# Joining two gelus of a chunk, with VectorE's second half waiting for GpSimd, in a banded-attention and MLP block

## The chip, the cores and the metric

The kernel runs on one core of a Trainium2 chip. The core has five engines that work side by side, each through its own queue in order: TensorE (PE in the profile; its weight loads are PEld), VectorE (DVE), ScalarE (ACT), GpSimd (POOL), and SyncE (SP), which here only issues DMAs. The metric is the device time of one execution in microseconds, as the median of several runs. The engines meet through semaphores: an instruction waits until a counter has reached a value, and raises another when it is done.

## The reference

For 16 sequences of 512 positions and 128 features, a block of attention over displacement differences and a gated MLP, each followed by a residual and a layer norm:

```python
disp = (x @ W_disp)          # 16 heads x 16 numbers
strain = disp[t - lag'] - disp[t]            # for 64 lags
bond_act   = gelu(strain @ W_strain + rel_emb @ W_pos)
damage_act = gelu(strain @ W_dmg + b_dmg)
logits = bond_act @ W_bond - 10 * sigmoid(damage_act @ W_dmg_out + b_dmg_out)
weights = softmax(logits over the 64 lags)
x = layernorm(x + (weights x windows of x @ W_val) @ W_cproj)
h = silu(x @ w1) * (x @ w2);  h = gelu(h @ h1);  h = gelu(h @ h2)
x = layernorm(x + h @ w3)
```

The two gelus of the attention are by far the largest part: for each position, head and lag, 16 numbers of each kind. Strain is linear in the projections, so the kernel folds W_strain and W_dmg into W_disp, projects once, and takes differences of projections at two positions.

## The kernel before, in words

**Chunks.** A batch (one sequence) has 32 chunks, c = 4g + v. A chunk holds two lags (8g + v and 8g + v + 4) for both halves of the heads, so up to 4 rows of 512 positions on 128 partitions, of width T - 8g; chunk 0 has only its second lag. Each chunk exists twice: the bond kind (BOND) and the damage kind (DMG).

**Who makes a chunk.** The projections of a batch stand in `pair` (SBUF), the damage ones with their bias also in `dsub`, and the bond ones of the current batch in the PSUM tile PA. VectorE writes the bond chunk into the ring `zv` in two instructions, one for each lag (L596). GpSimd writes the whole damage chunk into the ring `zp` in one instruction (L507): a difference of `pair` at the lag and of `dsub`. For v = 0 and g > 0 it takes, in place of `dsub`, `dshift`, a copy that stands 2 elements later and is fetched by a DMA (L417); for v = 3 its two operands change places, and the gelu gets a scale of -1. Each ring has 4 places.

**Who uses it.** ScalarE works one gelu over the damage chunk, then one over the bond chunk, in place (L822). TensorE contracts each (L947): eight matmul records 32 columns wide, four column groups side by side, into LD (damage) or LB (bond). When a chunk is contracted (`g_used`), its place in the ring is free. After the fourth chunk of a g, ScalarE takes a tanh of LD (L827) and VectorE combines it with LB into the logits (L629).

**The order of all other work.** The kernel is written as a pipeline over batches. An iteration goes through 32 slots, a chunk each; a slot has two positions, 64 in all. While batch b's chunks go through, batch b-1 is in the rest of its attention, and b-2 and b-3 in the MLP. Tables written out by hand (`PE_MLP`, `PE_MLP_SECOND`, `PE_ATT`, `PE_BLOCK`, `PE_PROJ` for TensorE, `ACT_AT`, `DVE_AT`, `POOL_AT`) say at which position each piece is put: V1 + 20 is position 20 of the next iteration. An engine does, in slot k, its chunk work and behind it the pieces of positions 2k and 2k + 1: on TensorE the damage contraction, pieces of 2k, the bond contraction, pieces of 2k + 1; on VectorE the first half of the chunk, pieces of 2k, the second half, pieces of 2k + 1. `BANK` says which of four PSUM banks a piece uses, and the counts for waits follow from the tables.

The pieces: `maxT`, `maxTT`, `maxB` (maximum of the logits over lags, through a DMA and transposes, then broadcast; L963 to L979), the subtraction (L662), the exponential (`exp`, L837, with a table load before and after it), transposes of the weights (`ev0a` to `ev3b`, L990), their copies out of PSUM (L672) and DMAs to a scratch buffer in DRAM and back as a band (L367, L378), eight banded products ("blocks", L1014), `normalise` (L678), `cproj` (L1022), residual and norm (L704 to L695), then `yT`, gate and up (L1037), h1 and h2 (L1050, in two parts each), `mlpout` (L1062), the last norm and the store (L388). ScalarE also copies the transposed maximum (L832) and the transposed y (L841) out of PSUM. `project` (L904) makes the next batch's projections: two through bank PD, which VectorE empties into `pair` (L570) and `dsub` (L574), and two into PA, emptied by L605 with a factor of -1.

**The beginning.** SP issues ten loads one behind the other, then the MLP weights; constants follow; the first projections take PD twice, the second after VectorE is done with the first.

## Time and profile before

| what | value |
|---|---|
| median of 2 runs | 2183.21 us (2182.89 to 2183.53) |
| the profiled execution's own time | 2181.3 us |
| its span in the profile | 2179.6 us |
| mean granted TensorE clock | 0.986 of full |
| TensorE busy | 2040.2 us, 94% |
| ScalarE busy | 2011.6 us, 92% |
| GpSimd busy | 1905.6 us, 87% |
| VectorE busy | 1828.5 us, 84% |

The span runs from the first to the last instruction. A share of the span is an average over a beginning in which the pipeline fills, thirteen periods that look alike, and an end without chunks. In a row of a group of instructions, the first number behind the bar is the time that the group was busy, the second the mean of one in ns, and what follows the second bar is the engine's idle time in front of them with what ended it. Ends of matmuls are modelled; their starts are records.

### The profile page before, as it was taken

Reading aid. Unit: us, or ns where it says so; the run is one execution under the profiler, and the core shown is the slowest. Engines: PE = TensorE matmul, PEld = TensorE weight load, DVE = VectorE, ACT = ScalarE, POOL = GpSimd, SP = SyncE. Lnnn points to the kernel's source line nnn. Section 1 sums busy time; section 2 is a strip of 40 time slices with the busy share of each in tenths; the row PEclk is TensorE's granted clock in tenths of the full one; section 3 lists DMA queues with packets and bytes.
Section 4 is the critical chain, followed back from the end, with each engine's and each line's share of the span. In section 5 each row is a group of like instructions: output and inputs, shape, how many; then the busy total and the mean of one; then the engine's idle time right before and its main releaser. Section 6 shows DMA issues by size and latency. Waiting matters only on the chain.

```text
span 2179.6 us, 47206 instructions
## 1 busy us (share of the span) xinstructions
PE 2040.2 (94%) x20438; PEld 849.8 (39%) x20438; DVE 1828.5 (84%) x2349; ACT 2011.6 (92%) x1428; POOL 1905.6 (87%) x600
## 2 busy tenths in 40 slices
PE   5667779999999999999999999999999999999887
PEld 1113234343434444343444434343443434344453
DVE  6787888989989898998989899898989889898521
ACT  5999999999999999999999999999999999999211
POOL 7999999999999999999999999999999999999000
PEclk9999999999999999999999999999999999999998
DMA  4002514152332516142251514224152523315250
GB/s 184 1 25 38 104 30 91 46 101 56 67 75 40 93 40 107 50 83 65 39 98 31 108 50 83 69 45 102 30 94 49 93 64 57 81 35 98 52 100 10
DMA packets 561359, 146.32 MB, mean 67 GB/s; under 512 B 531072, under 2 KB 548608, under 8 KB 560640
## 3 DMA queue, kind: packets, MB, share of 16 engines
q1 hardware_dynamic: 561152, 143.30, 32.6%
q8 instruction: 162, 2.65, 0.5%
q14 instruction: 45, 0.37, 0.1%
HBM read 88.15 MB, written 46.73 MB: 62 GB/s over the span
## 4 chain that ended last, share of the span: by engine, by line
PE 50%; ACT 34%; POOL 5%; DVE 5%; issue 4%; DMA 2%; SPq 0%; POOLq 0%; DVEq 0%
ACT zv L822 16%; ACT zp L822 14%; PE W L1050 12%; PE LB L947 11%; PE LD L947 10%; POOL zp L507 5%; PE W L1014 4%; PE W L1062 3%; PE W L1037 3%; PE W L990 2%; PE PD L990 2%; ACT hid L851 2%; DVE zv L596 1%; PE PD L904 1%; PE PA L904 1%
## 5 line engine op out<-in xcount | busy, mean ns | idle before, releaser
L596 DVE SCALAR_TENSOR_TENSOR zv<-pair,relR,PA 128x992 f32<-128x992 f32 (+7 forms) x1008 | 1187.1, 1214 | 24.0 <-PE LB L947 22.5
L507 POOL TENSOR_TENSOR zp<-dsub,pair 128x2016 f32<-128x2016 f32 (+8 forms) x272 | 984.5, 3638 | 67.0 <-DVE dsub L574 38.1
L822 ACT ACTIVATE zp<-zp 128x1856 f32<-128x1856 f32 (+8 forms) x512 | 916.2, 1789 | 14.1 <-POOL zp L507 13.3
L822 ACT ACTIVATE zv<-zv 128x1856 f32<-128x1856 f32 (+8 forms) x512 | 915.5, 1788 | 0.1
L947 PE MATMUL LD<-zp,ctr 128*32 128x496 f32 (+7 forms) x4032 | 520.5, 580 | 38.5 <-ACT th L827 20.0
L947 PE MATMUL LB<-zv,ctr 128*32 128x496 f32 (+7 forms) x4032 | 522.5, 581 | 23.5 <-ACT zv L822 20.6
L507 POOL TENSOR_TENSOR zp<-pair,dsub 128x2048 f32<-128x2048 f32 (+7 forms) x128 | 475.8, 3717 | 12.3 <-PE LD L947 12.3
L507 POOL TENSOR_TENSOR zp<-dshift,pair 128x2032 f32<-128x2032 f32 (+6 forms) x112 | 414.8, 3703 | 29.6 <-PE LD L947 28.6
L1050 PE MATMUL W<-hid,h1t 128*128 128x512 f32 x512 | 248.0, 614 | 1.2 <-ACT hid L851 0.7
L1050 PE MATMUL W<-hid,h2t 128*128 128x512 f32 x512 | 242.6, 610 | 0.0
L947 PEld LDWEIGHTS LD<-zp,ctr 128*32 128x32 f32 x4032 | 113.1, 110 | 292.3 <-issue 184.8
L947 PEld LDWEIGHTS LB<-zv,ctr 128*32 128x32 f32 x4032 | 99.7, 109 | 267.8 <-issue 147.5
L629 DVE SCALAR_TENSOR_TENSOR logit<-th,LB 128x512 f32<-128x512 f32 x128 | 87.7, 685 | 104.7 <-PE LB L947 72.0
L1050 PEld LDWEIGHTS W<-hid,h2t 128*128 128x128 f32 x512 | 92.1, 191 | 144.3 <-issue 133.4
L1050 PEld LDWEIGHTS W<-hid,h1t 128*128 128x128 f32 x512 | 88.7, 190 | 149.3 <-issue 145.9
L851 ACT ACTIVATE hid<-W 128x512 f32<-128x512 f32 x128 | 74.8, 585 | 77.3 <-PE W L1050 76.3
L512 POOL TENSOR_TENSOR ve<-mv,epst 128x4 f32<-128x4 f32 x32 | 6.4, 199 | 156.1 <-DVE mv L690 156.1
L1014 PEld LDWEIGHTS W<-band,vpad 128*32 128x32 f32 x4096 | 71.6, 110 | 71.1 <-issue 67.6
L827 ACT ACTIVATE th<-LD,bcol 128x512 f32<-128x512 f32 (+7 forms) x128 | 83.9, 655 | 6.1 <-PE LD L947 6.1
L990 PE MATMUL W<-perm,logit 128*128 128x128 f32 x512 | 72.3, 286 | 16.9 <-ACT logit L837 11.5
L1014 PE MATMUL W<-band,vpad 128*32 128x64 f32 x4096 | 81.6, 220 | 4.4 <-DMA band<-band_scratch 4.4
L662 DVE TENSOR_TENSOR logit<-logit,PD 128x512 f32<-128x512 f32 (+7 forms) x128 | 77.9, 652 | 8.9 <-PE PD L979 8.6
(114 smaller groups left out, 1788.6 us busy)
## 6 DMA issues: line engine op xcount, KB each, us to landing
band<-band_scratch SPq DMA_DIRECT2D x128, 512.0 KB, 4.7
band_scratch<-ev SPq DMA_DIRECT2D x128, 256.0 KB, 3.7
dshift<-dsub SPq DMA_DIRECT2D x16, 512.0 KB, 4.3
band_scratch<-logit SPq DMA_DIRECT2D x4, 1152.0 KB, 13.1
shift_buf<-gmax SPq DMA_DIRECT2D x32, 130.0 KB, 2.4
xTp<-in_xT SPq DMA_DIRECT2D x16, 256.0 KB, 4.6
xTv<-shift_buf SPq DMA_DIRECT2D x16, 256.0 KB, 3.4
xTv<-in_xT SPq DMA_DIRECT2D x16, 256.0 KB, 2.6
```

Of the source, the lines that this page charges most:

```text
L507: pool.tensor_tensor(o, first_in, second_in, ALU.subtract).then_inc(zp_ready, 1)
L596: ins = dve.scalar_tensor_tensor(out=z[:, i, :, 0:w], in0=pair_at(par, BOND, lag, [[T, 2], [1, w]]), scalar=relR[:, 63 - lag:64 - lag], in ...
L629: dve.scalar_tensor_tensor(out=logit[buf][:, T * g:T * g + T], in0=th[:, :], scalar=-5.0, in1=LB[:, :], op0=ALU.mult, op1=ALU.add).then_in ...
L662: ins = dve.tensor_tensor(lv[:, g, 0:w], lv[:, g, 0:w], W[BANK["maxB"]][:, 8 * g:], ALU.subtract)
L822: act.activation(z, z, ACT.Gelu, bias=0.0, scale=sign).then_inc(g_ready, 1)
L827: act.activation(th[:, 0:T - 8 * g], LD[:, 0:T - 8 * g], ACT.Tanh, bias=bcol[:, 0:1], scale=0.5).then_inc(tanh_done, 1)
L851: act.activation(dst[:, ob, :], W[BANK[name]][:, :], ACT.Gelu, bias=0.0).then_inc(w_free[BANK[name]], 1)
L947: mm = pe.matmul(bank[32 * q:32 * q + 32, 0:w], ctr[:, kind, v, :], src, start=(c % 4 == 0), stop=(c % 4 == 3))
L990: mm = pe.matmul(w[:, P * g:P * g + P], logit[buf][:, c0:c0 + P], perm[:, :], start=True, stop=True)
L1014: mm = pe.matmul(w[32 * q:32 * q + 32, t], lhs, band[:, k % 2, 4 * q + h, :], start=(h == 0), stop=(h == 3))
L1037: done(name, pe.matmul(w[:, :], wt[:, P * hb:P * hb + P], yT[:, :], start=True, stop=True))
L1050: mm = pe.matmul(w[:, :], wt[:, kb, P * ob:P * ob + P], src[:, kb, :], start=(kb == 0), stop=(kb == KB - 1))
```

## The change

One gelu for each chunk: the two rings become one, `zz`, whose places hold the bond and the damage part side by side, and ScalarE works one activation over both, with a scale of -1, where it worked two. It waits for VectorE's counter alone; VectorE's second half of a chunk waits for GpSimd's chunk. So that one sign serves both, all differences are "later minus now": VectorE subtracts twice, `pair` keeps the bond projections unnegated, and GpSimd's operands stand in one order for all v; `dshift` serves v = 0 and v = 1. The copies of the transposed maximum and of yT move from ScalarE to VectorE. Five of the ten first loads move to ScalarE's queue, and batch 0's second projection uses bank LB. All tables are new.

```diff
 PE_MLP = {
-    "yT": V2 + 23, "gate0": V2 + 24, "up0": V2 + 24, "gate1": V2 + 26, "up1": V2 + 26, "gate2": V2 + 32,
-    "up2": V2 + 32, "gate3": V2 + 36, "up3": V2 + 36, "h1_0": V2 + 42, "h1_1": V2 + 46, "h1_2": V2 + 51,
-    "h1_3": V2 + 58, "h2_0": V2 + 63, "h2_1": V3 + 7, "h2_2": V3 + 12, "h2_3": V3 + 15, "mlpout": V3 + 18,
+    "yT": V2 + 20, "gate0": V2 + 23, "up0": V2 + 23, "gate1": V2 + 30, "up1": V2 + 30, "gate2": V2 + 32,
+    "up2": V2 + 32, "gate3": V2 + 40, "up3": V2 + 40, "h1_0": V2 + 50, "h1_1": V2 + 57, "h1_2": V2 + 63,
+    "h1_3": V3 + 1, "h2_0": V3 + 7, "h2_1": V3 + 8, "h2_2": V3 + 11, "h2_3": V3 + 17, "mlpout": V3 + 19,
...
 PE_ATT = {
-    "cproj": V2 + 13, "maxT": V1 + 10, "maxTT": V1 + 12, "maxB": V1 + 13, "val0": V1 + 28, "ev0a": V1 + 21,
+    "cproj": V1 + 61, "maxT": V1 + 8, "maxTT": V1 + 12, "maxB": V1 + 15, "val0": V1 + 19, "ev0a": V1 + 21,
...
-PE_BLOCK = [V1 + 38, V1 + 39, V1 + 43, V1 + 46, V1 + 57, V1 + 60, V2 + 7, V2 + 7]
-PE_PROJ = [-STEP + 38, -STEP + 52, -STEP + 58, -STEP + 59]
+PE_BLOCK = [V1 + 37, V1 + 39, V1 + 41, V1 + 43, V1 + 46, V1 + 47, V1 + 53, V1 + 55]
+PE_PROJ = [-STEP + 34, -STEP + 43, -STEP + 59, -STEP + 59]
...
 DVE_AT = {
...
-    "group_max": [V1 + 5, V1 + 5, V1 + 5, V1 + 5, V1 + 6, V1 + 7, V1 + 8, V1 + 9], "lag_max": V1 + 16,
-    "subtract": [V1 + 20, V1 + 20, V1 + 20, V1 + 20, V1 + 22, V1 + 23, V1 + 23, V1 + 24],
-    "evict_a": [V1 + 27, V1 + 32, V1 + 34, V1 + 40], "evict_b": [V1 + 29, V1 + 33, V1 + 38, V1 + 40],
+    "group_max": [V1 + 6, V1 + 6, V1 + 8, V1 + 8, V1 + 9, V1 + 9, V1 + 9, V1 + 9], "lag_max": V1 + 15,
+    "subtract": [V1 + 22, V1 + 22, V1 + 23, V1 + 23, V1 + 23, V1 + 25, V1 + 25, V1 + 25],
+    "evict_a": [V1 + 27, V1 + 31, V1 + 35, V1 + 38], "evict_b": [V1 + 31, V1 + 35, V1 + 38, V1 + 41],
...
-        zv = sb("zv", [P, ZV_RING, 2048])
-        zp = sb("zp", [P, ZP_RING, 2048])
+        zz = sb("zz", [P, RING, 2, 2048])
...
-                    if v == 0 and g > 0:
+                    if v < 2 and g > 0:
                         pool.wait_ge(dshift_in, 16 * (it + 1))
                         near = dshift[:, 2:2 + run]
...
-                    first_in, second_in = (later, now) if v == 3 else (now, later)
-                    pool.tensor_tensor(o, first_in, second_in, ALU.subtract).then_inc(zp_ready, 1)
+                    pool.tensor_tensor(o, later, now, ALU.subtract).then_inc(zp_ready, 1)
...
+                    if i == 1:
+                        dve.wait_ge(zp_ready, NCH * it + c + 1)
                     lag = 8 * g + v + 4 * i
                     ins = dve.scalar_tensor_tensor(out=z[:, i, :, 0:w], in0=pair_at(par, BOND, lag, [[T, 2], [1, w]]),
                                                    scalar=relR[:, 63 - lag:64 - lag], in1=PA[:, :, 0:w],
-                                                   op0=ALU.add, op1=ALU.add)
+                                                   op0=ALU.subtract, op1=ALU.subtract)
...
+                def copy_max(b):
+                    ready(b, "maxTT")
+                    dve.tensor_copy(maxrow[:, 0:T], W[BANK["maxTT"]][0:H, :]).then_inc(w_free[BANK["maxTT"]], 1)
...
+                def y_transposed(b):
+                    ready(b, "yT")
+                    dve.tensor_copy(yT, W[BANK["yT"]][:, :]).then_inc(w_free[BANK["yT"]], 1)
...
-                def gelu(kind, c):
-                    ring, size, made = ((zv, ZV_RING, zv_ready), (zp, ZP_RING, zp_ready))[kind]
-                    act.wait_ge(made, NCH * it + c + 1)
-                    z = slot_rows(ring, c, size, c)
-                    sign = -1.0 if kind == DMG and c % 4 == 3 else 1.0
-                    act.activation(z, z, ACT.Gelu, bias=0.0, scale=sign).then_inc(g_ready, 1)
+                def gelu(c):
+                    g, v, w, first = chunk_parts(c)
+                    act.wait_ge(zv_ready, NCH * it + c + 1)
+                    z = zz[:, c % RING, :, 2 * T * first:].rearrange("p k (s t) -> p k s t", t=T)[:, :, :, 0:w]
+                    act.activation(z, z, ACT.Gelu, bias=0.0, scale=-1.0).then_inc(g_ready, 1)
...
                 if i == 1:
-                    pe.wait_ge(dsub_ready, 2 * b + 1)
+                    if b == 0:
+                        bank = LB[:, :]
+                    else:
+                        pe.wait_ge(dsub_ready, 2 * b + 1)
...
-                    pe.wait_ge(g_ready, NACT * it + n + 1)
+                    pe.wait_ge(g_ready, NCH * it + c + 1)
```

## Rows read from the trace of the kernel before

**Rows 1.** The page, busy time and share of the span by engine.

```profile
PE 2040.2 (94%) x20438; PEld 849.8 (39%) x20438; DVE 1828.5 (84%) x2349; ACT 2011.6 (92%) x1428; POOL 1905.6 (87%) x600
```

**Rows 2.** Timeline: GpSimd's and ScalarE's first chunks (start, length, engine, line, shape).

```profile
137.50 9.96 POOL L507 TENSOR_TENSOR zp<-dsub,pair 128x1024 f32<-128x1024 f32 x3
...
257.04 9.93 POOL L507 TENSOR_TENSOR zp<-dsub,pair 128x1024 f32<-128x1024 f32 x3
...
380.85 9.91 POOL L507 TENSOR_TENSOR zp<-dsub,pair 128x1024 f32<-128x1024 f32 x3 [1.98 <-DVE dsub L574]
...
386.54 1.05 ACT L822 ACTIVATE zp<-zp 128x1024 f32<-128x1024 f32 x1
...
1895.03 1.05 ACT L822 ACTIVATE zp<-zp 128x1024 f32<-128x1024 f32 x1
```

**Rows 3.** Timeline of the beginning (idle time before, and its releaser, in brackets).

```profile
7.72 0.94 DVE L545 COPY zp<-zp 16x128 f32<-16x128 f32 x1 [1.78 <-DMA boraw<-in_b_dmg_out]
...
16.78 2.08 PE L904 MATMUL PD<-xTp,wpair 128*128 128x512 f32 x2 [1.51 <-DVE dsub L574]
...
20.40 9.89 POOL L507 TENSOR_TENSOR zp<-dsub,pair 128x1024 f32<-128x1024 f32 x3 [11.81 <-DVE dsub L574]
```

**Rows 4.** Windows: length, busy PE, PEld, DVE, ACT, POOL, clock, DMA share, GB/s.

```profile
150.00:270.00 120.00, 89.62 (x1028) 33.63 (x1024) 98.17 (x107) 118.98 (x77) 116.79 (x33) 0.94 0.36 69
261.00:386.70 125.70, 108.59 (x1208) 44.02 (x1204) 109.32 (x131) 123.68 (x86) 119.49 (x35) 0.96 0.33 66
...
1015.08:1140.78 125.70, 124.92 (x1292) 52.57 (x1284) 113.27 (x146) 125.27 (x91) 118.70 (x37) 1.00 0.35 68
```

**Rows 5.** Timeline of TensorE in one period: contractions and what follows.

```profile
1036.73 1.05 PE L947 MATMUL LB<-zv,ctr 128*32 128x504 f32 x8
1037.60 1.03 PE L947 MATMUL LD<-zp,ctr 128*32 128x504 f32 x8
1038.56 0.66 PE L963 MATMUL PD<-ident,xTv 128*128 128x128 f32 x4
...
1093.54 1.01 PE L947 MATMUL LB<-zv,ctr 128*32 128x480 f32 x8
1094.37 0.99 PE L947 MATMUL LD<-zp,ctr 128*32 128x480 f32 x8
```

**Rows 6.** Pieces of the chain that ended last (start, length, engine, tile, line).

```profile
1036.73 1.78 ACT zp L822
1038.52 1.77 ACT zv L822
...
1093.61 0.94 PE LB L947 x8
```

**Rows 7.** Groups of ScalarE's instructions, shapes apart.

```profile
L822 ACT ACTIVATE zp<-zp 128x2016 f32<-128x2016 f32 x64 | 120.3, 1880 | 1.1 <-POOL zp L507 1.1
...
L837 ACT ACTIVATE logit<-logit 128x4096 f32<-128x4096 f32 x16 | 57.9, 3621 | 0.2
...
L841 ACT ACTIVATE hid<-W 128x512 f32<-128x512 f32 x16 | 9.4, 586 | 7.8 <-PE W L1029 7.8
```

**Rows 8.** Groups of VectorE's instructions in one period, 1015.08 to 1140.78.

```profile
L596 DVE SCALAR_TENSOR_TENSOR zv<-pair,relR,PA 128x1024 f32<-128x1024 f32 (+7 forms) x64 | 75.6, 1215 | 1.5 <-PE LB L947 1.4
...
L662 DVE TENSOR_TENSOR logit<-logit,PD 128x512 f32<-128x512 f32 (+7 forms) x8 | 4.9, 651 | 0.0
```

**Rows 9.** Groups of GpSimd's instructions, shapes apart.

```profile
L507 POOL TENSOR_TENSOR zp<-dsub,pair 128x2032 f32<-128x2032 f32 x32 | 120.6, 3790 | 0.0
...
L507 POOL TENSOR_TENSOR zp<-dshift,pair 128x2032 f32<-128x2032 f32 x16 | 60.7, 3791 | 1.0 <-DMA dshift<-dsub 1.0
...
L507 POOL TENSOR_TENSOR zp<-dsub,pair 128x1024 f32<-128x1024 f32 x16 | 37.9, 2371 | 38.1 <-DVE dsub L574 38.1
```

**Rows 10.** Timeline of TensorE in the tail: h1_0 and block 2.

```profile
2079.45 3.70 PE L1050 MATMUL W<-hid,h1t 128*128 128x512 f32 x8
2084.53 0.66 PE L1014 MATMUL W<-band,vpad 128*32 128x64 f32 x32 [1.39 <-DMA band<-band_scratch]
```

More of the change, by code:

```diff
@@ L52 @@
 NACT = len(ACT_ORDER)
-ZV_RING, ZP_RING = 4, 4
+RING = 4
 STEP = 2 * NSLOT
@@ L569, in copy_projection @@
                 dve.wait_ge(proj_ready, 4 * b + i + 1)
[L570 removed]
+                bank = LB if b == 0 and i == 1 else PD
+                dve.tensor_copy(pair_row(buf, DMG, 1 - i), bank[:, :]).then_inc(d_copied, 1)
             def copy_d(b, buf, i):
[L574 removed]
+                bank = LB if b == 0 and i == 1 else PD
+                dve.tensor_scalar(dsub[buf][:, 1 - i, :], bank[:, :], cols[:, 2:3], None, ALU.add).then_inc(dsub_ready, 1)
             for i in range(2):
@@ L874, in body, with load @@
                     if exists(it, 0):
-                        gelu(DMG, k)
+                        gelu(k)
                     others(2 * k)
-                    if exists(it, 0):
-                        for c in bonds_of(k):
-                            gelu(BOND, c)
                     others(2 * k + 1)
+            def load(dst, src):
+                act.dma_start(dst, src).then_inc(setup_in, 16)
+            load(boraw[:, :], b_dmg_out.rearrange("(a b) -> a b", b=1).partition_broadcast(P).rearrange("p a b -> p (a b)"))
+            load(wvec[:, 3:19], W_strain)
+            load(wvec[:, 19:35], W_dmg)
+            load(wposr[:, :], W_pos)
+            load(relt[:, :], relT)
             act.wait_ge(pool_const, POOL_CONSTS)
```

83 lines of the change are left out of this document (31 added, 52 removed), and 8 rows, old and new, of the table BANK.

## The prediction

> **What bounds the kernel now.** I read the busy shares first. TensorE is busy for 94% of the span, ScalarE 92%, GpSimd 87%, VectorE 84% [rows 1]: no engine stands out, and a share over the span hides a beginning and an end in which only some engines work. So I cut the span at the kernel's own period. GpSimd's first chunk of a batch (the only one of 1024 elements) starts at 137.50, 257.04 and 380.85, ScalarE's first gelu of a batch at 386.54 and 1895.03 [rows 2]. The steps are 119.5 and 123.8 us at first, and (1895.03 - 386.54) / 12 = 125.7 us from then on. So the profiled run is: 20.4 us until GpSimd's first chunk [rows 3], 117.1 us for batch 0, 119.5, 123.8, thirteen periods of 125.7 (to about 2021), and a tail of about 159 without gelus, 2179.6 in all; its own time is 2181.3, and the median of the runs 2183.2, 1.9 above it. I work out differences and add them to the median.
>
> One period by engine [rows 4]: TensorE 124.92 of 125.70, ScalarE 125.27, GpSimd 118.70, VectorE 113.27. Two engines are full at once. Since the ends of matmuls are modelled, I check TensorE by starts. In a stretch that the chain of waits gives to ScalarE (near 1037), a contraction 504 wide starts 0.87 before the next; in one that it gives to TensorE (near 1094), one 480 wide starts 0.83 before the next [rows 5, 6]. That is 1.73 ns a column in both: TensorE works at the same pace when ScalarE is said to be the limit.
>
> The Trainium skill (Perfetto Trace Analysis, Identifying the Most-Contended Engine) holds that matmul busy time is a poor measure of how near TensorE is to its limit, and points to the busy share of weight loads instead. That share is 39% [rows 1], so by the rule TensorE would have room, and the rule makes the first rival below. The equal spacing of starts speaks against it here.
>
> **The change part by part.**
>
> *One gelu instead of two.* A 2016-wide gelu lasts 1880 ns, the one 4096-wide activation (the exponential) 3621 [rows 7]: (3621 - 1880) / 2080 = 0.837 ns an element. But the gain of a join is not the whole fixed part of 1880 - 1687 = 193 ns: two neighbouring 2016-wide gelus follow each other at 1.79 [rows 6], so 0.09 of it already overlaps, and 0.10 is left. Thirty-two joins a period save 32 x 0.10 = 3.2 us of ScalarE; the ends are 0 and 32 x 0.193 = 6.2.
>
> *Two copies leave ScalarE.* The transposed-max copy lasts as long as the other (586 ns for the yT copy [rows 7]); with the same 0.1 overlap, about 0.95 a period. ScalarE's period: 125.27 - 3.2 - 0.95 = 121.1. VectorE's instructions of that width that read PSUM, the subtractions, last 651 ns [rows 8]; two copies of 0.6 each after overlap make 113.27 + 1.2 = 114.5. Cover for them: VectorE has 11 us of room in a period.
>
> *The new wait.* VectorE's second half of chunk c waits for GpSimd's chunk c. Behind it on VectorE stand all its other pieces, and ScalarE's whole chunk waits for VectorE. From TensorE's release of chunk c-4 to its next need of chunk c runs: GpSimd 3.8, VectorE's half 1.2, the joined gelu 3.5, and TensorE's contraction 0.85, some 9.5 us with the steps between. Four slots of the period give 4 x 125.7 / 32 = 15.7. So 6 us of slack on average, where the DMG ring had about 9 (its gelu was half as long and did not wait for VectorE). I price this wait at nothing in the likeliest case, because TensorE stays the last to finish; its other end is a rival.
>
> *GpSimd's operand order, and the shifted copy for v = 1 too.* Chunks from the shifted and the plain copy last the same, 3791 and 3790 ns at 2032; chunk 0 is slow, 2371 for 1024 [rows 9], 2.32 ns an element against 1.87. It is the only one whose two operands start a multiple of 4 elements apart. Taking second minus first operand modulo 4, all other chunks now have 1 or 2 (v = 3 through its swapped order, v = 0 through the shift of 2). The new order gives 2, 1, 2, 1 for v = 0 to 3 and chunk 0 again 0, but chunk 1 (g = 0, where the shifted copy isn't used) gets 3, which no chunk had. I take chunk 0's rate for it: 0.45 x 2048 = +0.9 us a batch on GpSimd, covered in the steady period (118.70 + 0.9 < 124.7), paid in the first batches; the other end is 0. For the rest I take 0; their other end, all 23 chunks with a new order (v = 0, 1, 2) at chunk 0's rate, is 21 us a period, and I give that 2 in 100. The load of the shifted copy now waits on SP for one chunk more (v = 1 of the last g); six chunks still pass before its first use, so it stays hidden.
>
> *TensorE's work.* No matmul comes or goes. A piece 128 columns wide between contractions costs more than its columns (the contraction before such a piece, 1037.60 to 1038.56, takes 0.96 instead of 0.87 [rows 5]). So I counted the positions of a period that hold such pieces, in the old tables and the new: 29 and 29. TensorE's floor therefore stays. Its own waits sum to about 1 us a period (0.78 idle [rows 4] and a little hidden under modelled ends), so the floor is 124.7. Now that ScalarE has 4 us to spare, most but not all of that can go: I take 125.0, 0.7 less a period, 13 x 0.7 = -9.1. Ends: -1.0 a period (-13) and, for a few new waits of the placements (block 2 moves from 43 to 41 while its last eviction moves from 40 to 41), +1.0 (+13).
>
> *First batches.* Batch 0 is GpSimd's: 117.1 us, its plain sum of chunks; +0.9 for chunk 1. In the second, ScalarE is busy 118.98 of 120 [rows 4]; without 4 us of work GpSimd's 117.2 + 0.9 takes over: 119.5 - 118.1, -1.4. In the third ScalarE has 123.68 of 125.7 and TensorE only 108.6; new limit about 120.3: -3.5. Ends for all three: +1 and -7.
>
> *Beginning.* VectorE sits 1.78 idle for the last of ten loads, issued one after the other, and TensorE's second projection 1.51 for VectorE's use of PD [rows 3]. Five loads move to ScalarE's queue and that projection goes to LB: -3.0 (ends 0 and -3.3). SP's queue is shorter by five issues; ScalarE's table load behind its five issues is not needed until long after.
>
> *Tail.* With no gelus, TensorE's order meets DMA. Before, all of h1_0 (3.70 us) lies between blocks 1 and 2 and hides most of the band read; 1.39 idle is left [rows 10]. Now only gate 3 (about 1.9) lies there, and h1_0 follows block 5; blocks 2 to 5 wait for reads in a row. I estimate 3.70 - 1.9 = 1.8 lost at block 2, some 4 at blocks 3 to 5, and 1 won because half of h2_2 moves in front of the maximum's broadcast: +5. Ends -3 and +12. The earlier cproj changes nothing: the same h2 work of the batch before still stands in front of the last yT.
>
> **Sum:** -3.0 + 0.9 - 1.4 - 3.5 - 9.1 + 5 = -11.1; 2183.2 - 11.1 = 2172.1, say **2172 us**, 0.5% faster.
>
> **The rivals.**
>
> *TensorE has room after all.* Then the period falls to ScalarE's 121.1 (GpSimd's 118.70 + 0.9 lies below), about 121.5 with a little friction: 13 x -4.2 = -55, with -2.0 from the other terms 2126. For it: busy ends are modelled, and weight loads fill only 52.57 of a period [rows 4]. The Trainium skill's rule above points the same way. Against it: the pace of starts, the same in both stretches. Chance 0.06.
>
> *VectorE starves ScalarE (slower).* Place: the bunches of VectorE's other pieces, eight maxima at positions 6 to 9 and eight subtractions at 22 to 25, 0.65 each [rows 8], 5.2 a bunch. Until now, up to four finished bond chunks could carry ScalarE over them; now VectorE can't be ahead of GpSimd. VectorE's difference work is 75.6 a period [rows 8], GpSimd's chunks 117.2, so 41.6 is all that GpSimd's pace leaves VectorE for 113.27 - 75.6 + 1.2 = 38.9 of other work: enough only if it is spread. If both bunches are exposed, ScalarE's period is 121.1 + 10.4 = 131.5, +5.8 x 13 = +75, 2183.2 - 2.0 + 75 = 2256. It decides from 4.6 us of exposure (then ScalarE is back at 125.7) and passes 2% from about 8.1. For it: the last producer of each chunk is now the one engine with the unevenest load. Against it: 6 us slack in the ring, and in the old period VectorE was only a chunk or two ahead anyway. The full form has 0.10, with GpSimd's slow order (0.02) 0.12; a mild form (2187 to 2226) 0.12.
>
> *The joined gelu saves nothing.* If the fixed part was already hidden, ScalarE keeps 125.27 - 0.95 = 124.3, beside TensorE's 124.7 the period is about 125.4, and little is won early: -3 + 0.9 - 0.5 - 1 - 4 + 5 = -2.6, 2181. Against it: the one 4096-wide activation is 0.14 shorter than two of 2016, though longer by 64 elements. Chance 0.08.
>
> **How the numbers follow.** The likeliest case has 0.62 and its own range 2158 to 2190. To hold 8 in 10 I leave out the first rival (0.06) and the full second one (0.12), and take the mild one in: 2152 to 2215. By 2% either way, about what a measurement of this kernel can tell from no change: faster 0.06, the same 0.82, slower 0.12.
>
> **What would show it.** Right: a steady period of 124.7 to 125.3, TensorE busy in all but half a microsecond of it, ScalarE near 121 and idle for the first time (for VectorE), the chain almost wholly on TensorE; GpSimd's chunks still 3.8; batch 0 at 118; the tail some 5 longer with idle time before blocks 2 to 5. Wrong: TensorE idle for ScalarE several microseconds a period, with ScalarE waiting for VectorE just after positions 9 and 25 (second rival); a period near 121 (first); a gelu of 4096 that takes 3.8 (third).

## The result, and the profile after

The changed kernel takes 2229.4 us (2228.51 to 2230.23), the kernel before 2183.2: a ratio of 1.0212, with a 95% interval of 1.0182 to 1.0241. The interval takes in 2%, so whether it is slower by more or by less than that can't be said; that it is slower is clear. The forecast was 2172, so the sign was wrong and the time lies above the range. The profiled execution took 2230.2, its span is 2228.5, 48.9 longer than before.

The page's busy times, the row that answers to [rows 1]:

```profile
PE 2057.1 (92%) x20438; PEld 860.5 (39%) x20438; DVE 1851.0 (83%) x2381; ACT 1958.4 (88%) x884; POOL 1920.0 (86%) x600
```

ScalarE lost 53 us of work, and the span grew by 49. TensorE's busy time grew by 17 with the same matmuls, the rest is waiting. The timeline has marks that cut the span into the same stretches in both kernels: GpSimd's first chunk [rows 3], and the exponential, one a batch, at the same position in both tables. In the changed kernel:

```profile
15.95 2.34 POOL L493 TENSOR_TENSOR zz<-pair,dsub 128x1024 f32<-128x1024 f32 x1 [7.37 <-DVE dsub L562]
```

```profile
186.32 3.62 ACT L832 ACTIVATE logit<-logit 128x4096 f32<-128x4096 f32 x1 [0.83 <-DVE logit L654]
...
306.84 3.62 ACT L832 ACTIVATE logit<-logit 128x4096 f32<-128x4096 f32 x1 [0.20 <-DVE logit L654]
...
437.20 3.62 ACT L832 ACTIVATE logit<-logit 128x4096 f32<-128x4096 f32 x1
...
566.09 3.62 ACT L832 ACTIVATE logit<-logit 128x4096 f32<-128x4096 f32 x1
...
1984.04 3.62 ACT L832 ACTIVATE logit<-logit 128x4096 f32<-128x4096 f32 x1
```

and in the kernel before (the first two are 186.24 and 306.00):

```profile
433.52 3.62 ACT L837 ACTIVATE logit<-logit 128x4096 f32<-128x4096 f32 x1
...
559.24 3.62 ACT L837 ACTIVATE logit<-logit 128x4096 f32<-128x4096 f32 x1
...
1942.02 3.62 ACT L837 ACTIVATE logit<-logit 128x4096 f32<-128x4096 f32 x1
```

| stretch | before | after | difference |
|---|---|---|---|
| start to GpSimd's first chunk | 20.40 | 15.95 | -4.45 |
| to the 1st exponential | 165.84 | 170.37 | +4.53 |
| to the 2nd | 119.76 | 120.52 | +0.76 |
| to the 3rd | 127.52 | 130.36 | +2.84 |
| to the 4th | 125.72 | 128.89 | +3.17 |
| eleven periods | 11 x 125.71 | 11 x 128.90 | +35.2 |
| to the end | 237.58 | 244.46 | +6.9 |

Most of it (38 of 49 us) is the period: +3.2, where 0.7 less was forecast. One period by engine (windows, columns as in [rows 4]):

```profile
1467.89:1596.99 129.10, 125.87 (x1278) 52.68 (x1278) 114.45 (x147) 121.93 (x55) 119.67 (x36) 1.00 0.35 66
```

ScalarE 121.93 (forecast 121.1), VectorE 114.45 (114.5), GpSimd 119.67 (119.6): the work of these three came out within 0.8 us of what was worked out. A gelu of 4032 elements lasts 3558 ns, 202 less than two of 2016 [rows 7]; what the join takes off ScalarE in a period, the overlap of neighbours left out, is 2.6 us (by the run with two gelus below), where 3.2 was forecast. GpSimd's chunk 1, with the operand offset that no chunk had before, lasts 4520 ns:

```profile
L821 ACT ACTIVATE zz<-zz 128x4032 f32<-128x4032 f32 x64 | 226.1, 3558 | 7.6 <-DVE zz L585 7.3
```

```profile
L493 POOL TENSOR_TENSOR zz<-pair,dsub 128x2048 f32<-128x2048 f32 x1 | 4.5, 4520 | 0.0
```

What did not come out is TensorE: 125.87 busy in place of 124.92, and idle 3.2 in place of 0.8. The waits of TensorE over 1160 us (9.0 periods; us in total, times, longest), after and then before (9.2 periods):

```profile
PE W L1008 <- issue: 7.4, 8, 1.3
PE LD L941 <- ACT zz L821: 5.7, 18, 0.4
PE W L1031 <- DVE hid L714: 4.7, 6, 0.8
PE LD L941 <- ACT th L826: 4.1, 9, 0.5
PE W L1008 <- DMA band<-band_scratch: 1.9, 3, 0.9
```

```profile
PE W L1062 <- ACT hid L851: 3.9, 9, 0.4
PE W L990 <- DVE ev L672: 1.7, 9, 0.2
PE W L1037 <- ACT hid L841: 1.5, 9, 0.2
```

Read the two lists side by side: three kinds of short waits became five, each under 0.9 us a period; with three smaller ones, not shown, they are 26.4 us in all, against 7.1: 2.9 a period, before 0.8. There is no one new wait to point at. They are: "issue" (TensorE in the middle of a block, with nothing that it waits for), the joined gelu and a tanh (behind the exponential), VectorE's emptying of a gate bank, and the band read. ScalarE in the same period, around the exponential:

```profile
1455.44 3.51 ACT L821 ACTIVATE zz<-zz 128x3968 f32<-128x3968 f32 x1
1462.58 0.60 ACT L842 ACTIVATE hid<-W 128x512 f32<-128x512 f32 x1 [3.63 <-PE W L1044]
1463.07 3.51 ACT L821 ACTIVATE zz<-zz 128x3968 f32<-128x3968 f32 x1
1466.59 1.28 ACT L832 ACT_TABLE_LOAD   x1
1467.89 3.62 ACT L832 ACTIVATE logit<-logit 128x4096 f32<-128x4096 f32 x1
1471.52 1.28 ACT L821 ACT_TABLE_LOAD   x1
```

First ScalarE stands 3.63 for a hidden-layer product of TensorE, and right behind it spends 6.2 on the exponential and its table loads. TensorE then runs dry three times (0.46, 0.36, 0.28) until 1487. Each engine waits for the other in the same 30 us. Whether this is what costs the time is tried below.

### The profile page after: what moved, and what is told of

Read it like the earlier page. It is cut to its first block, busy times and chain, and to the rows that moved or that the text cites. A ratio compares the mean times of both kernels' runs of the same rounds, so it can differ in the third digit from the quotient of the medians.

```text
span 2228.5 us, 46821 instructions
## 1 busy us (share of the span) xinstructions
PE 2057.1 (92%) x20438; PEld 860.5 (39%) x20438; DVE 1851.0 (83%) x2381; ACT 1958.4 (88%) x884; POOL 1920.0 (86%) x600
## 4 chain that ended last, share of the span: by engine, by line
PE 57%; ACT 17%; POOL 12%; DVE 6%; issue 5%; DMA 4%; SPq 0%; POOLq 0%; DVEq 0%
PE W L1044 20%; ACT zz L821 12%; POOL zz L493 12%; PE LD L941 11%; PE LB L941 11%; PE W L1008 3%; PE W L1031 3%; DVE zz L585 3%; DMA band<-band_scratch 2%; PE PD L973 2%; ACT logit L832 2%; PE PA L899 1%; PE W L984 1%; PE PD L899 1%; ACT L821 1%
## 5 line engine op out<-in xcount | busy, mean ns | idle before, releaser
L821 ACT ACTIVATE zz<-zz 128x3712 f32<-128x3712 f32 (+8 forms) x512 | 1707.9, 3381 | 31.0 <-DVE zz L585 29.1
L585 DVE SCALAR_TENSOR_TENSOR zz<-pair,relR,PA 128x992 f32<-128x992 f32 (+7 forms) x1008 | 1189.5, 1215 | 72.2 <-POOL zz L493 63.2
L493 POOL TENSOR_TENSOR zz<-pair,dsub 128x2048 f32<-128x2048 f32 (+8 forms) x288 | 1055.4, 3693 | 17.0 <-PE LD L941 8.9
L493 POOL TENSOR_TENSOR zz<-pair,dshift 128x2032 f32<-128x2032 f32 (+6 forms) x224 | 827.3, 3703 | 79.5 <-PE LD L941 77.2
L941 PE MATMUL LD<-zz,ctr 128*32 128x496 f32 (+7 forms) x4032 | 530.1, 586 | 64.1 <-ACT zz L821 37.5
L941 PE MATMUL LB<-zz,ctr 128*32 128x496 f32 (+7 forms) x4032 | 527.2, 585 | 8.2 <-DVE logit L617 8.2
L941 PEld LDWEIGHTS LD<-zz,ctr 128*32 128x32 f32 x4032 | 102.1, 110 | 320.7 <-issue 145.7
L941 PEld LDWEIGHTS LB<-zz,ctr 128*32 128x32 f32 x4032 | 114.0, 111 | 237.7 <-issue 182.4
L1008 PE MATMUL W<-band,ones 128*32 128x64 f32 x4096 | 86.6, 223 | 7.5 <-issue 7.5
L1031 PE MATMUL W<-hid,w1t 128*128 128x512 f32 x128 | 73.8, 659 | 14.1 <-DVE hid L714 8.7
```

The source lines that it names most:

```text
L493: pool.tensor_tensor(o, later, now, ALU.subtract).then_inc(zp_ready, 1)
L585: ins = dve.scalar_tensor_tensor(out=z[:, i, :, 0:w], in0=pair_at(par, BOND, lag, [[T, 2], [1, w]]), scalar=relR[:, 63 - lag:64 - lag], in ...
L821: act.activation(z, z, ACT.Gelu, bias=0.0, scale=-1.0).then_inc(g_ready, 1)
L941: mm = pe.matmul(bank[32 * q:32 * q + 32, 0:w], ctr[:, kind, v, :], src, start=(c % 4 == 0), stop=(c % 4 == 3))
L1008: mm = pe.matmul(w[32 * q:32 * q + 32, t], lhs, band[:, k % 2, 4 * q + h, :], start=(h == 0), stop=(h == 3))
L1031: done(name, pe.matmul(w[:, :], wt[:, P * hb:P * hb + P], yT[:, :], start=True, stop=True))
```

## The experiments

The question was which of three things costs the 3.2 us a period: the join with its longer hold on a ring place, the new wait, or the new places. All times are compared with the kernel before on the same chip (2180 to 2182); the period is the mean spacing of exponentials in the steady part of the profiled run (over the ten periods from the fourth exponential on, in the changed kernel 566.09 to 1855.64, it is 128.96; over eleven, 128.90).

| kernel | us | ratio (95%) | period |
|---|---|---|---|
| before | 2180 to 2183 | 1 | 125.7 |
| changed kernel | 2229.4 | 1.0212 (1.0182 to 1.0241) | 129.0 |
| join alone | 2308.3 | 1.0575 (1.0558 to 1.0593) | 134.4 |
| old places, copies on VectorE, two gelus | 2271.0 | 1.0400 (1.0366 to 1.0434) | 131.4 |
| the same, joined | 2387.4 | 1.0948 (1.0932 to 1.0965) | 139.9 |
| the same, joined, ScalarE waits for both | 2362.6 | 1.0829 (1.0811 to 1.0847) | 139.3 |
| new places, two gelus, copies on ScalarE | 2282.3 | 1.0464 (1.0447 to 1.0482) | 132.9 |
| new places, two gelus, copies on VectorE | 2233.6 | 1.0238 (1.0223 to 1.0254) | 129.6 |
| new places, joined, ScalarE waits for both | 2227.5 | 1.0216 (1.0200 to 1.0231) | 129.0 |

### Parts of the change alone

*The join at the old places.* All tables and GpSimd's places as before; the two copies stay on VectorE, at positions chosen for this run (first ScalarE's table, then VectorE's):

```diff
-    "tanh": [8, 19, 24, 33, 40, 48, 56, V1 + 1], "copy_max": V1 + 15, "exp": V1 + 23, "yT": V2 + 25,
+    "tanh": [8, 19, 24, 33, 40, 48, 56, V1 + 1], "exp": V1 + 23,
...
-    "values": [V1 + 34, V1 + 58],
+    "values": [V1 + 34, V1 + 58], "copy_max": V1 + 17, "yT": V2 + 27,
```

> The joined gelu with its waits, but every piece at its old place (the two copies on VectorE at positions 17 and 27). If the join costs the time (VectorE behind GpSimd, ScalarE behind both, one ring), the steady period stays near 128.6 us and the time near 2220 or above. If the new places cost it, the period is 125.0 to 125.7 and the time 2175 to 2185.

This took 2387.4 us. *The new places without the join* (the kernel before with the new tables, its two copies on ScalarE at V1 + 15 and V2 + 24):

> Two gelus and two rings as before, but every piece at its new place (the two copies on ScalarE at positions 15 and 24). If the new places cost the time, the period is 128 to 129 us and the time 2220 to 2235. If the join costs it, the period is near 125.7, and with the 10 us that the tail has lost the time is near 2193.

This took 2282.3 us, more than either theory gave. So both halves are slower than the whole, as is to be expected if the places were laid out for the join. But the first run also had the copies moved. So the same with two gelus, and without VectorE's wait for GpSimd:

```diff
-                    act.wait_ge(zv_ready, NCH * it + c + 1)
-                    z = zz[:, c % RING, :, 2 * T * first:].rearrange("p k (s t) -> p k s t", t=T)[:, :, :, 0:w]
-                    act.activation(z, z, ACT.Gelu, bias=0.0, scale=-1.0).then_inc(g_ready, 1)
+                    for kind, made in ((DMG, zp_ready), (BOND, zv_ready)):
+                        act.wait_ge(made, NCH * it + c + 1)
+                        z = zz[:, c % RING, kind, 2 * T * first:].rearrange("p (s t) -> p s t", t=T)[:, :, 0:w]
+                        act.activation(z, z, ACT.Gelu, bias=0.0, scale=-1.0).then_inc(g_ready, 1)
```

> The old places with everything of the change but the join: the ring of pairs, the operand order, the copies on VectorE, the new beginning; two gelus for each chunk, the damage one waiting for GpSimd, the bond one for VectorE, no wait of VectorE for GpSimd. Theory J (the join costs the 206 us that the joined gelu took more at the old places): 2170 to 2195. Rival (the copies on VectorE at these places, or GpSimd's new operand order, cost it): above 2250.

This took 2271.0 us: the rival had a point, since 90 us of that loss come without any join. The join and its wait make the other 116 or so. TensorE there waits 2.0 a period at `cproj` for VectorE's normalise and 1.6 at a gate for a norm of VectorE (18.0 and 14.3 us in 1160), which has the two copies in its queue now; what the operand order adds to this was not tried by itself. To be free of it, the join alone: every place and both copies as before.

> The kernel before with the join alone: the ring of pairs, one gelu a chunk, VectorE's second half waiting for GpSimd, the operand order and the beginning that come with it; every place as before, both copies on ScalarE at their old places. The old places with two gelus and the copies on VectorE took 2271, with the joined gelu 2363 to 2387. Theory J (a joined chunk holds its place longer, 14.7 us a round, and the old order of pieces lets no more than 15.7 pass): 2260 to 2330. Rival (the join is harmless, and only the copies on VectorE broke the old order): 2170 to 2195.

This took 2308.3 us: the join alone, with the operand order and the beginning that come with it, costs 126 us. Where, by the waits of TensorE (1160 us, 8.6 periods) and of the others (583.83 to 1121.97, four periods):

```profile
PE LD L942 <- ACT zz L810: 37.4, 18, 3.0
PE W L1057 <- ACT hid L839: 16.4, 8, 2.0
PE W L985 <- DVE ev L661: 5.2, 9, 0.6
```

```profile
POOL zz L494 <- PE LD L942: 48.4, 25, 3.8
...
ACT zz L810 <- DVE zz L586: 30.0, 20, 2.6
...
DVE zz L586 <- PE LB L942: 25.2, 20, 2.7
...
DVE zz L586 <- POOL zz L494: 12.0, 13, 1.3
```

Read it as a circle: TensorE waits for the gelu (4.3 a period), the gelu for VectorE (7.5), VectorE for a place that TensorE frees (6.3), and GpSimd for the same place (12.1; in the kernel before 4.7). VectorE's wait for GpSimd is the smallest of them, 3.0.

*The new wait undone*, at the new places and at the old ones (with the copies on VectorE):

```diff
-                    if i == 1:
-                        dve.wait_ge(zp_ready, NCH * it + c + 1)
...
+                    act.wait_ge(zp_ready, NCH * it + c + 1)
                     act.wait_ge(zv_ready, NCH * it + c + 1)
```

> The changed kernel, but ScalarE waits for GpSimd and VectorE itself, and VectorE's second half no longer waits for GpSimd. VectorE then can run ahead of GpSimd again. If VectorE's wait is what costs, the period falls from 128.6 to about 126 and the time to about 2195. If it costs nothing by itself (VectorE idles 63 us for GpSimd in the whole run, 1.9 in a steady period), the time stays within 6 us of 2229.

> The joined gelu at the old places, as in the run that took 2387, but ScalarE waits for GpSimd's and VectorE's counters itself, and VectorE's second half doesn't wait for GpSimd, so VectorE may run ahead of GpSimd by as many places as the ring has. In that run ScalarE waited 220 us for VectorE. Theory V (VectorE's wait for GpSimd takes away VectorE's head start, and its bunches of other pieces then starve ScalarE): below 2300. Rival (one gelu for both kinds costs it, whoever waits): 2365 to 2400.

These took 2227.5 and 2362.6 us. At the new places nothing can be told of a cost of the wait (the intervals of the two ratios overlap almost whole). At the old ones its undoing takes 25 of 206 us back, 13 of them before the fourth exponential (581.63 in place of 594.95), and the period is 139.3 where it was 139.9. Whoever waits, a joined gelu can't begin until both kinds are there: VectorE's wait is not the main cause.

*Two gelus at the new places*, copies on VectorE: the edit as above in the changed kernel, without VectorE's wait.

> The changed kernel with its ring, places, copies and operand order, but again two gelus for each chunk: the damage one waits for GpSimd, the bond one for VectorE, and VectorE's second half doesn't wait for GpSimd. ScalarE has 3.2 us a period more to do (122.0 + 3.2 = 125.2), and TensorE can begin the damage contraction after half of the gelu work. Theory J (the join itself costs at these places): below 2220. Theory Q (the new places cost, and the join only pays for part of it): 2235 to 2285, the period at least 129.5, as ScalarE has less to spare.

This took 2233.6 us, below the 2235 of theory Q by little, and far from J. One period there (the fourth busy time is ScalarE's):

```profile
1342.15:1472.11 129.96, 126.68 (x1279) 52.86 (x1278) 114.36 (x147) 124.50 (x88) 119.67 (x36) 1.00 0.34 66
```

The mean period is 129.6: 2.6 us of work taken off ScalarE by the join bring 0.7. At the new places the join is worth 4 us, which can't be told from nothing by the two intervals (1.0212 and 1.0238 in the table), and at the old ones it costs 126. Without it the new places cost 52 us with the copies on VectorE, 102 with them on ScalarE.

*The beginning alone*, in the kernel before:

> The kernel before with the beginning of the changed one (five loads on ScalarE's queue, batch 0's second projection through LB) and nothing else. The changed kernel's first GpSimd chunk starts 4.45 earlier; if that time is kept to the end: 2176 to 2179. If the pipeline gives it back in the first batches: 2180 to 2183.

This took 2180.2 us, a ratio of 0.9992 (0.9983 to 1.0001). GpSimd's first chunk starts at 15.96, the first, second and third exponential come 2.1 earlier, the last 2.3, and in the whole time nothing that can be told from no change is left.

### How much slack a ring place gives

The prediction had 6 us of slack: 15.7 us for four places, less 9.5 for the work in a round. A ring of three measures it, in the changed kernel (`RING = 3`, the index counted over all chunks) and, for the damage kind, in the kernel before:

```diff
-RING = 4
+RING = 3
...
-                            src = zz[:, c % RING, kind, T * s:T * s + w]
+                            src = zz[:, (NCH * it + c) % RING, kind, T * s:T * s + w]
```

> The changed kernel with a ring of three places in place of four. From TensorE's release of a place to its next use run some 9.5 us (GpSimd 3.8, VectorE's half 1.2, the gelu 3.5, the contraction 0.9); three places give 3 x 129.0 / 32 = 12.1 us, four give 16.1. Theory A (the ring's slack is what the bursts of the other engines use up, so that a place is worth much): a period of 133 or more, 2290 or more. Rival (the ring has slack to spare, as the prediction had it, and the waits come from the places of single pieces): a period below 130, 2229 to 2245.

> The kernel before with three places in place of four in the damage ring (the bond ring keeps four). The changed kernel lost 433 us with three places, so one round there takes some 14.7 us (3 x 157 / 32) and the four places leave 1.4. Theory L (the join made the round longer, since a place is held by GpSimd, VectorE's half and a gelu of 3.5 one after the other; before, GpSimd 3.8, a gelu of 1.9 and a contraction of 0.9 leave room): below 2330. Rival (the order of pieces on the engines made the round as long before): 2400 or more.

These took 2662.0 us (1.2205, 1.2186 to 1.2224) and 2332.2 us (1.0688, 1.0672 to 1.0703; theory L had less than 2330). One period of each:

```profile
1287.03:1444.18 157.15, 132.41 (x1276) 54.19 (x1276) 116.29 (x148) 124.13 (x55) 120.07 (x36) 0.97 0.29 55
```

```profile
1132.82:1269.34 136.52, 129.38 (x1278) 55.59 (x1277) 113.76 (x145) 126.11 (x89) 118.85 (x36) 0.96 0.32 63
```

By the prediction's reckoning three places give 12.1 us at the period of 129.0, more than the 9.5 of work in a round, so three places should have cost the changed kernel nothing; they cost 433 us. If the ring were the limit at every chunk, a round would take 3 x 157.15 / 32 = 14.7 us with the joined gelu, and 3 x 136.5 / 32 = 12.8 before. These are estimates, and upper ends: in these periods GpSimd waits for a place at 20 and at 7 of 32 chunks. Four places at the old pace give 15.7, so by them the slack was 2.9 or more and is 1.0 or more with the join. The work in a round is 9.5; the rest, up to five us, would be the time that a chunk stands behind other pieces in the queue of each engine that it passes, which no run separates. (The granted clock is 0.97 and 0.96 in these rows, which makes the rounds a little long.)

### 4 us a period less on one engine at a time

Each engine's share of the chunk work, cut by 4 us a period in the changed kernel: GpSimd's and VectorE's differences and the gelus narrower, or the contractions of the second to fourth chunk of each g (the diff in the order GpSimd, VectorE, ScalarE, TensorE; each line is a kernel of its own).

```diff
-                    run = 2 * T - 8 * g
+                    run = 2 * T - 8 * g - (0 if it == 0 and c < 5 else 34)
...
+                    w = w if it == 0 and c < 5 else w - 28
...
+                    w = w - 18
...
+                    w = w if c % 4 == 0 else w - 48
```

> The changed kernel, with each of GpSimd's chunks 68 elements narrower (34 in each of its two rows; the first five chunks of all stay whole), so that a part of the damage differences is left out: 32 x 68 x 1.87 ns = 4.0 us a period less on GpSimd, nothing less on any other engine. Its period is 128.6 against 125.8 of TensorE's busy time. Theory A (the chain goes round through the ring: a late place makes GpSimd late, GpSimd makes VectorE's half late, that the gelu, that TensorE, so a shorter chunk at any engine of the round shortens it): 1 to 3 us a period back, 2190 to 2215. Theory B (TensorE alone paces the period, and its own work or gaps between its matmuls grew): 2222 to 2232. Batches 0 and 1 are GpSimd's in either case, and give 4 to 7 of these.

> The changed kernel, with VectorE's bond differences 56 elements narrower in each of 63 instructions (28 in each of two rows; a part of the bond differences is left out): about 4.1 us a period less on VectorE, half of it between GpSimd's end and the gelu. Theory A: 0.5 to 2.5 us a period, 2197 to 2222. Theory B: 2226 to 2232. If VectorE's bunches of other pieces hold up ScalarE (the second rival of the prediction), this gives the most of the four: below 2195.

> The changed kernel, with each joined gelu 144 elements narrower (18 in each of eight rows; there the differences go on without a gelu): 32 x 144 x 0.837 = 3.9 us a period less on ScalarE, whose 122 us a period then are 118. Theory A: 1.5 to 3.5 us a period, 2180 to 2210, since the gelu is the longest step of the round but one. Theory B: 2224 to 2232.

> The changed kernel, with the contractions of the second, third and fourth chunk of each g 48 columns narrower (the last 48 positions get the first chunk of the g alone): 48 contractions x 48 x 1.73 ns = 4.0 us a period less on TensorE. Theory A: 1 to 3.5 us a period, 2180 to 2215, no more than for the other engines of the round. Theory B: the full 4.0 in each of 13 periods and the third batch, 2172 to 2180.

| 4 us a period less on | us | period |
|---|---|---|
| nothing (changed kernel) | 2229.4 | 129.0 |
| GpSimd | 2223.8 | 129.0 |
| VectorE | 2229.2 | 129.0 |
| ScalarE | 2225.1 | 128.5 |
| TensorE | 2207.2 | 127.2 |

Neither theory holds: B's ranges take in the runs of GpSimd, VectorE and ScalarE, but that of TensorE gives far less than B's 4.0; A's take in that one alone. GpSimd's whole gain lies before the fourth exponential (560.93 in place of 566.09), VectorE gives nothing, ScalarE 0.5 of 3.9, TensorE 1.7 of 4.0. No engine's load sets this period, and TensorE's sets it only in part: its waits grow when its work shrinks. With the narrower contractions its waits over 1160 us are:

```profile
PE W L1009 <- issue: 9.1, 7, 1.8
PE LD L942 <- ACT zz L821: 9.1, 20, 0.5
PE W L1009 <- DMA band<-band_scratch: 7.3, 10, 1.4
PE LD L942 <- ACT th L826: 5.6, 9, 0.6
PE W L1032 <- DVE hid L714: 3.6, 6, 0.6
PE PD L985 <- ACT logit L832: 3.2, 9, 0.4
```

Compare this with the list of the changed kernel above: the same waits, all but one longer, and a new one at the transposes. Of the 4.0 us that TensorE no longer had to do, 2.3 were not won.

### Single waits taken away

*The wait for the hidden-layer product ahead of the exponential* (3.63 on ScalarE): the product earlier on TensorE.

```diff
-    "h2_2": V3 + 11, "h2_3": V3 + 17, "mlpout": V3 + 19,
+    "h2_2": V3 + 11, "h2_3": V3 + 15, "mlpout": V3 + 19,
...
-    "h2_2": V3 + 15, "h2_3": V3 + 17, "mlpout": V3 + 19,
+    "h2_2": V3 + 14, "h2_3": V3 + 15, "mlpout": V3 + 19,
```

> The changed kernel with the last piece of h2 on TensorE at position 15 instead of 17, and the second part of the third at 14. ScalarE stands 3.63 us for that piece in a steady period, just ahead of the exponential. If that stall is on the path, the period falls by 2 to 3.5 us, to 125.5 to 126.5, and the time to about 2190 to 2200. If the path only finds another wait, the time stays within 6 us of 2229.

This took 2260.4 us (1.0367, 1.0352 to 1.0383), slower by 31, which neither case of the expectation had: TensorE now waits 2.5 a period at the value rows, for VectorE (22.3 in 1160 us), a wait that wasn't there.

*The table loads*: a tanh for the exponential.

```diff
-                    act.activation(v, v, ACT.Exp).then_inc(exp_done, 1)
+                    act.activation(v, v, ACT.Tanh, bias=epst[:, 0:1], scale=1.0).then_inc(exp_done, 1)
```

> The changed kernel with a tanh in place of the exponential (the exponential of the softmax is left out): the same 3.6 us on ScalarE, but none of the two table loads of 1.28 around it, so 2.56 us a period less, all of it at one place. In the changed kernel TensorE waits three times for a gelu or a tanh in the 12 us behind the exponential, 1.1 us a period. The narrower gelus took 3.9 us a period from ScalarE, spread over 32 places, and gave 0.5. Theory E (ScalarE's long block there starves TensorE, because with one joined gelu only whole chunks can be held ready): 0.9 to 2.5 us a period, 2194 to 2216. Rival (ScalarE's time doesn't matter at any place): 2224 to 2230.

This took 2221.2 us (1.0181, 1.0164 to 1.0198), a period of 128.1: 2.56 us less at this place give 0.9, 3.9 us spread evenly gave 0.5. The waits for a gelu or tanh behind the exponential are gone from TensorE's list; a wait for VectorE at the transposes (0.4 a period) and more of the others came. The place seems to matter more than the sum, as theory E had it, but the time lies between the two ranges, nearer to the rival's.

*The gaps inside the blocks.* Blocks 4 to 7 further apart, or half of each block's matmuls left out:

```diff
-PE_BLOCK = [V1 + 37, V1 + 39, V1 + 41, V1 + 43, V1 + 46, V1 + 47, V1 + 53, V1 + 55]
+PE_BLOCK = [V1 + 37, V1 + 39, V1 + 41, V1 + 43, V1 + 49, V1 + 51, V1 + 56, V1 + 58]
```

> The changed kernel with blocks 4 to 7 at positions 49, 51, 56 and 58 (in place of 46, 47, 53 and 55). In the changed kernel's steady part TensorE stands still inside or just behind a block 11 times, with nothing that it waits for in the trace (0.4 to 1.6 us, 10.95 in all); the kernel before, whose blocks 4 to 7 lie at 57, 60, 71 and 71, has no such gap. Theory P (TensorE gets its instructions too slowly where six blocks of 64 short matmuls each lie close together): the gaps go, 8 to 14 us less, 2215 to 2221. Rival (the gaps are only where another wait shows, and the time is set elsewhere): 2226 to 2233.

```diff
-                    for wt, c0 in ((vpad[:, k % 4, :, :, :], 0), (None, 256)):
+                    for wt, c0 in ((None, 256),):
```

> The changed kernel without the value half of each banded product (32 of 64 matmuls in each of eight blocks are left out): 8 x 0.445 = 3.56 us a period less on TensorE, and 256 of its 1278 matmuls a period. Narrower contractions with 4.0 us less at the same number of instructions gave 1.7 us a period (2207). Theory P (TensorE's gaps inside the blocks come from the number of short instructions there): the gaps go, and the period falls by about 1.5 + 0.9 = 2.4, 2190 to 2202. Rival (the gaps have nothing to do with the number of instructions): they stay, 2204 to 2214.

These took 2242.1 us (1.0277, 1.0262 to 1.0292) and 2212.9 us (1.0140, 1.0125 to 1.0155). Apart, the gaps fall from 7.4 to 3.4 us, and the kernel is 13 us slower (a period of 129.7), outside both ranges: bond contractions now wait for VectorE's combine:

```profile
PE LB L941 <- DVE logit L617: 8.9, 9, 1.1
...
PE W L1008 <- issue: 3.4, 3, 1.6
```

With half the matmuls there is no such gap at all, as theory P had it. But the time is the rival's: the period falls by 1.3 (to 127.7), no more than 3.56 us less on TensorE would give at the rate of the narrower contractions, and the other waits take up the rest:

```profile
PE W L1031 <- DVE hid L714: 9.9, 10, 1.0
PE LD L941 <- ACT th L826: 9.2, 26, 0.5
PE LD L941 <- ACT zz L821: 8.9, 26, 0.4
PE W L993 <- DVE t L672: 8.0, 9, 1.4
```

No version tried beats the kernel before by more than the 0.1% of the new beginning, which can't be told from no change.

## Why the prediction was wrong, step by step

*The step that failed: the new period, the term of -9.1 in the sum.* The prediction held that TensorE stays the last to finish, that ScalarE's 4 us to spare take most of TensorE's 0.8 us of waiting away, and that "a few new waits" of the placements cost at most +1.0 a period: 125.0, at worst 126.7. Measured: 128.9, 3.2 more than before, more than three times the bad end. TensorE waits 2.9 a period in place of 0.8, in five kinds of small waits. What the runs show in its place: these losses come with the new places. With two gelus, the new places in the kernel before have a period of 132.9, and with all else of the change but the join 129.6, so they are slow without any join. Which of the placements costs how much stays open: pieces moved one at a time (2260 and 2242) brought other waits.

*The placements, more closely.* The new tables win most of what the join costs back (2308 to 2229), but they are not neutral. Counting the positions where short pieces lie between contractions (29 and 29) said nothing about waits. TensorE's busy time rose by about 1.0 too, with the same matmuls; waits shorter than the modelled end of a matmul would show so, but what it is was not settled.

*The slack in the ring: wrong as well.* The new wait and the longer hold of a place were priced at nothing because of "6 us of slack", worked out from 9.5 us of work in a round. By that, three places would do; one place less cost 433 us. The estimate from three places is a slack of 1.0 or more at the old pace, where 2.9 or more was. The mechanism (the join holds each place longer) stood in the prediction; the price was taken from busy times without the queues that a chunk passes on its way. Its price shows at the old places: 126 us for the join with what comes with it, 116 between the two runs with the copies on VectorE (92 with VectorE's wait undone). In the changed kernel itself the ring is hardly waited for more than before: in one period GpSimd waits 6.2 us for a place (before 4.8) and VectorE 0.3 (before 1.4). So the lack of slack is not shown to be what costs the 3.2.

*ScalarE's saving: nearly right, and worth little.* 121.9 against 121.1 forecast: 3.3 us less, not 4.15. The error was to expect that an engine's spare time passes to TensorE. At the new places 2.6 us off ScalarE bring 0.7.

*VectorE's wait on GpSimd: rightly priced at nothing at the new places* (2227.5 without it), so the second rival, VectorE's bunches starving ScalarE, is not what happened there: 4.1 us less on VectorE gave nothing. The outcome was that rival's in sign and lies just above the end of its mild form (2226), but not by its mechanism. With the join alone, ScalarE does wait 7.5 us a period for VectorE, so the rival describes in part the change without its new places; there VectorE in turn waits longer for the place (6.3) than for GpSimd (3.0).

*The first rival* (TensorE has room, 2126) fell too. The Trainium skill (Perfetto Trace Analysis, Identifying the Most-Contended Engine) would judge the room on TensorE by the share of weight loads, beside the share of peak FLOPs. That share is 39% before and after, and still only work taken from TensorE gave back a good part of itself, 1.7 of 4.0; by that rule alone, the trace doesn't agree. The Trainium skill (Perfetto Trace Analysis, Optimization Strategy) says that the same gap, repeated on the engine that ought to be full, can mean too few buffers. The trace agrees in that TensorE's wait for the joined gelu comes back twice in every period (18 in 9), and one place less costs 433 us. Whether a fifth place would close these waits was not tried.

*The first batches.* Chunk 1 of GpSimd is slow, as forecast: 4520 ns, a little under the 2048 x 2.32 = 4750 of chunk 0's rate. The gains of 1.4 and 3.5 in the second and third batch did not come: the stretches to the second and third exponential are 0.8 and 2.8 longer. The new beginning brought 4.45 at GpSimd's first chunk, but alone only 2.1 at the first exponential (3.0 forecast), and 1.2 in the whole time, which is within what can't be told apart. In the changed kernel the first exponential comes no earlier at all (186.32 against 186.24). The prediction's cut of the span goes from GpSimd's marks over to ScalarE's, so its parts add up to some 6 us less than the 2179.6; as only differences were added, the sum doesn't suffer.

*The tail.* From the end of the last gelu it is 169.4 us long, before 159.2: +10.2, forecast +5, within its bounds of -3 and +12, but not for the reason given. Waits at blocks and value rows:

```profile
2115.66 1.08 PE L1008 MATMUL W<-band,vpad 128*32 128x64 f32 x32 [2.70 <-DMA band<-band_scratch]
...
2124.61 1.08 PE L1008 MATMUL W<-band,vpad 128*32 128x64 f32 x32 [2.37 <-DMA band<-band_scratch]
...
2130.61 1.36 PE L993 MATMUL W<-wval,xTv 128*128 128x128 f32 x8 [2.44 <-DVE t L672]
...
2141.38 0.66 PE L1008 MATMUL W<-band,vpad 128*32 128x64 f32 x32 [0.88 <-DMA band<-band_scratch]
```

Only one of them stands where it was expected, at block 2 (2124.61): 2.37 where 1.39 was. Block 0 (2115.66) had waited before too, 1.76, and block 1 0.90; blocks 3 to 5 wait for no read. The value rows wait for VectorE, which the prediction didn't have, and 0.88 comes at block 7. In the sums over both tails (length, TensorE's busy time), after and then before, most of the 10.2 is busy time:

```profile
sum 169.60, PE 141.16 PEld 77.38 DVE 51.90 ACT 25.40 POOL 6.02; mean PE 47.05 PEld 25.79 DVE 17.30 ACT 8.47 POOL 2.01
```

```profile
sum 159.20, PE 132.21 PEld 70.87 DVE 52.43 ACT 25.69 POOL 6.03; mean PE 44.07 PEld 23.62 DVE 17.48 ACT 8.56 POOL 2.01
```

TensorE is idle for 28.4 us, before 27.0. What the prediction left out is the length, the second column of the rows: a block's first half lasts 1.08 in the first two, 0.66 at 2141 and in [rows 10]. The windows (the granted clock, an average of its two levels, is the third number from the end) show it, after and then before:

```profile
2110.00:2145.00 35.00, 24.85 (x555) 18.02 (x554) 9.00 (x11) 2.48 (x3) 0.00 (x0) 0.80 0.85 152
```

```profile
2062.00:2090.00 28.00, 21.10 (x323) 12.93 (x322) 10.13 (x14) 3.67 (x5) 0.00 (x0) 1.00 0.96 162
```

In the stretch with the waits, TensorE was granted 0.80 of its clock where it had had 1.00: an estimate of 24.85 x 0.2 = 5 us, as large as the term that was forecast. That the total came within the bounds is luck: the waits that were forecast are mostly not there. That the waits brought the clock down is not shown, as TensorE's busy share of the two stretches is much the same (71% and 75%).

## What to carry to other kernels

Slack in a ring isn't places times the time of a chunk, less the work in a round: take a place away and measure what it costs. In a kernel whose order is laid out by hand to within a microsecond, work taken off one engine is worth what the engine that waits for it gets back: here between nothing (4 us off GpSimd or VectorE) and 0.9 us (2.56 off ScalarE around the exponential), and 1.7 of 4.0 where it was TensorE's own. A part of such a change, tried without its places, tells of the places first. Where a period is made up of many waits of half a microsecond, the removal of one may only move the time to others.

## What the runs showed of the hardware

TensorE can stand still inside or just behind a run of short matmuls with nothing in the trace that it waits for: 0.25 to 1.6 us, eleven times in the steady part of the changed kernel, where six blocks of 64 lie close together. With four of the blocks moved apart four such gaps were left, with half of the matmuls none, and the kernel before has none. What TensorE lacks in them is not shown. GpSimd's subtraction depends on how its operands lie to each other: 4.52 us for the 2048 elements of chunk 1 with its operands in the new order, where second minus first is 3 modulo 4, and a mean of 3.82 in the kernel before for chunks of that size, where it is 1 or 2.
